# The opening of a two-layer transformer kernel: rotation, second norm and query copies divided anew among three engines

## The edit

x comes in three transfers (two tiles, two, four) in place of two. TensorE's two idle loops have 36 and 28 transposes in place of 56 and 44, and it turns each tile of half 0 as soon as that tile is normalised. The rotation of group 0 is divided: GpSimd does the first half of the rows, VectorE the second; VectorE makes the high part of the key stack, ScalarE that of the query stack. The statistics of half 1 go ahead of the first bias addition; its normalising goes from GpSimd to ScalarE, ahead of step -1. Two query copies (`take_qT(0, 1)` and `take_qT(1, 0)`) go from VectorE to ScalarE. ScalarE splits the second weight piece behind the features of half 0, and runs one small Exp ahead of the first stacks. At the end, GpSimd adds tiles 0 and 1 of each half and VectorE 2 and 3, in place of even and odd.

```diff
-WARM_UP = (14, 11)
+WARM_UP = (9, 7)
...
-            for half in range(2):
-                load(X[:, TPB * half:TPB * (half + 1), :], x[:, TPB * half:TPB * (half + 1), :], x_in[half])
+            for part, tiles in enumerate((slice(0, 2), slice(2, TPB), slice(TPB, TILES))):
+                load(X[:, tiles, :], x[:, tiles, :], x_in[part])
...
             keep_warm(WARM_UP[0])
-            for c in range(CH):
-                norm_to_features(0, 0, c)
+            for t in range(TPB):
+                pe.wait_ge(normed, t + 1)
+                for c in range(CH):
+                    mm = pe.transpose(PS[:, norm_bank(0, 0, c), t * P:(t + 1) * P], XN[:, t, c * P:(c + 1) * P],
+                                      ident[:, :])
+                    if t == TPB - 1:
+                        mm.then_inc(xT_ready, 1)
...
-            def rope(unit):
+            def rope_second_half():
...
+            def split_first_hi():
+
+                dve.wait_ge(rope_done, 2)
+                dve.wait_ge(zeroed, 1)
+                dve.tensor_copy(*k_hi(0, 0)).then_inc(stack_hi, 1)
...
-                    if has_b and u == 3:
+                    if has_b and u == 3 and m + 1:
                         take_qT(m + 1, 1)
...
-                    if has_a and u == FIRST_TURN:
+                    if has_a and u == FIRST_TURN and m + 1:
                         take_qT(m + 2, 0)
...
             for c in range(CH):
                 norm_lo(0, 0, c)
-            for unit in range(2):
-                take_qkv(0, unit)
-            for unit in range(2):
-                rope(unit)
+            dve.wait_ge(x_in[2], 16)
+            for t in tiles_of(1):
+                statistics(t)
+            take_qkv(0, 0)
+            variances(1)
+            take_qkv(0, 1)
+            rope_second_half()
+            split_first_hi()
             split_first_lo()
             take_qT(0, 0)
-            dve.wait_ge(x_in[1], 16)
-            for t in tiles_of(1):
-                statistics(t)
-            variances(1)
             root(0, 1)
+            shift(0, 1)
...
             split_weights(0)
-            split_weights(1)
             for c in range(CH):
                 norm_hi(0, 0, c)
+            split_weights(1)
             split_weights(2)
-            for part in range(2):
-                split_hi(0, part)
+            root(0, 1)
+            act.activation(SD[:, 0:TPB], ident[:, 0:TPB], ACT.Exp)
+            split_hi(0, 0)
             for h in range(2):
                 take_kT(0, h)
-            root(0, 1)
+            for t in tiles_of(1):
+                normalise(0, t)
...
+            pool.wait_ge(rope_in, 16)
+            rope(0)
             split_weights(1)
-            pool.wait_ge(rope_in, 16)
             split_weights(2)
...
-            for tile in range(0, TILES, 2):
-                pool.wait_ge(out_scaled, tile + 1)
-                pool.tensor_tensor(X[:, tile, :], X[:, tile, :], XN[:, tile, :], ALU.add).then_inc(out_ready_even, 1)
+            for half in range(BATCH):
+                for t in range(2):
+                    tile = half * TPB + t
+                    pool.wait_ge(out_scaled, tile + 1)
+                    pool.tensor_tensor(X[:, tile, :], X[:, tile, :], XN[:, tile, :],
+                                       ALU.add).then_inc(out_ready_first, 1)
```

More of the change, by code:

```diff
@@ L81 @@
 NEWTONS = ((1, 0), (3, 0))
-DVE_NORMS, POOL_NORMS = ((0, 0), (1, 1)), ((0, 1), (2, 1))
-ACT_NORMS = ((1, 0), (2, 0), (3, 0), (3, 1))
-SHIFTS = ((2, 0), (3, 1))
+DVE_NORMS, POOL_NORMS = ((0, 0), (1, 1)), ((2, 1),)
+ACT_NORMS = ((0, 1), (1, 0), (2, 0), (3, 0), (3, 1))
+SHIFTS = ((0, 1), (2, 0), (3, 1))
 NORM_AT = (7, 9)
@@ L224, in two_layers @@
         ROUTE = (FIRST, SECOND)
-        x_in = [sem(f"x_in{half}") for half in range(2)]
+        x_in = [sem(f"x_in{part}") for part in range(3)]
         rows_in, tables_in = sem("rows_in"), sem("tables_in")
@@ L266, in two_layers @@
         logits_ready, router_exp, routed = sem("logits_ready"), sem("router_exp"), sem("routed")
-        out_scaled, out_ready, out_ready_even = sem("out_scaled"), sem("out_ready_odd"), sem("out_ready_even")
+        out_scaled = sem("out_scaled")
+        out_ready_first, out_ready_last = sem("out_ready_first"), sem("out_ready_last")
         block = ctx.enter_context(nc.Block())
@@ L316, in rope_sum, with k_hi @@
             return ROPED[s][:, :, rows, :], ROPED[s][:, :, rows, :], ROT[:, :, rows, :], ALU.add
+        def k_hi(layer, s):
+            src = QK[s] if layer else ROPED[s]
+            k2 = KS[s][:, :, :].rearrange("p r (a b d) -> p r a b d", a=2, b=2)[:, :, :, 0, :]
+            return k2, src[:, 1].unsqueeze(2).broadcast_to([P, TPB * HPG, 2, HD])
         def q_lo(layer, s):
@@ L372, in _ @@
                 for j in range(2):
-                    for t, ready in ((0, out_ready_even), (1, out_ready)):
+                    for t in range(2):
                         tile = half * TPB + 2 * j + t
-                        sp.wait_ge(ready, tile // 2 + 1)
+                        sp.wait_ge((out_ready_first, out_ready_last)[j], 2 * half + t + 1)
                         sp.dma_start(out[:, tile, :], X[:, tile, :]).then_inc(out_stored, 16)
@@ L398, in norm_to_features @@
                     if (l, half) in names:
-                        pe.wait_ge(s, names.index((l, half)) + 1)
+                        pe.wait_ge(s, (names.index((l, half)) + 1) * (TPB if names is DVE_NORMS else 1))
                 to_features(half, c, norm_bank(l, half, c))
@@ L801, in normalise @@
                 for t in tiles_of(half):
-                    ins = dve.tensor_scalar(XN[:, t, :], X[:, t, :], MV[:, t, 0:1], RSTD[:, t:t + 1],
-                                            ALU.subtract, ALU.mult)
-                ins.then_inc(normed, 1)
+                    dve.tensor_scalar(XN[:, t, :], X[:, t, :], MV[:, t, 0:1], RSTD[:, t:t + 1],
+                                      ALU.subtract, ALU.mult).then_inc(normed, 1)
             def take_lo(n, half, c, bank):
@@ L824, in take_qkv @@
                     if layer == 0:
-                        need(dve, rope_part, 6 * g - 6)
+                        need(dve, rope_part, 6 * g - 9)
                     if i == 0:
@@ L835, in take_qkv @@
                                   bias.broadcast_to([P, 3, 2, HPG * HD]), ALU.add).then_inc(qkv_taken, 2)
-            def rope(unit):
[L839 to L844, removed]
+            def rope_second_half():
+                rows = slice(2 * HPG, 4 * HPG)
+                dve.wait_ge(rope_in, 16)
+                dve.wait_ge(qkv_taken, 4)
+                own.done(dve.tensor_tensor(*rope_cos(0, rows)))
                 for j in range(2):
-                    dve.tensor_tensor(*rope_sin(0, rows, j)).then_inc(rope_part, 1)
-                dve.wait_ge(rope_part, 3 * unit + 3)
+                    own.done(dve.tensor_tensor(*rope_sin(0, rows, j)))
+                after_own()
                 dve.tensor_tensor(*rope_sum(0, rows)).then_inc(rope_done, 1)
+            def split_first_hi():
+                dve.wait_ge(rope_done, 2)
+                dve.wait_ge(zeroed, 1)
+                dve.tensor_copy(*k_hi(0, 0)).then_inc(stack_hi, 1)
             def split_first_lo():
@@ L1091, in add_output @@
                 dve.wait_ge(out_scaled, tile + 1)
-                dve.tensor_tensor(X[:, tile, :], X[:, tile, :], XN[:, tile, :], ALU.add).then_inc(out_ready, 1)
+                dve.tensor_tensor(X[:, tile, :], X[:, tile, :], XN[:, tile, :], ALU.add).then_inc(out_ready_last, 1)
             def finish(half):
@@ L1100, in finish @@
                     dve.tensor_tensor(XN[:, tile, :], y, DSC[:, :], ALU.mult).then_inc(out_scaled, 1)
-                add_output(half * TPB + 1)
-                add_output(half * TPB + 3)
-            dve.wait_ge(x_in[0], 16)
+                for t in range(2, TPB):
+                    add_output(half * TPB + t)
             for t in tiles_of(0):
+                if t % 2 == 0:
+                    dve.wait_ge(x_in[t // 2], 16)
                 statistics(t)
             variances(0)
-            dve.wait_ge(std_ready, 1)
-            dve.reciprocal(RSTD[:, 0:TPB], SD[:, 0:TPB]).then_inc(rstd_ready, 1)
+            root(0, 0)
             normalise(0, 0)
@@ L1211, in take_kT, with take_qT @@
                 act.copy(KT[g % 2][rows, h, :], PS[rows, (T1, T0)[p], :]).then_inc(kT_taken, 1)
+            def take_qT(g, p):
+                act.wait_ge(qT_ready, 2 * g + p + 1)
+                act.copy(QT[g % 2][:, p, :], PS[:, (T0, T1)[p], :]).then_inc(qT_taken, 1)
             def take_mT(g, p):
@@ L1229, in split_hi @@
                 else:
-                    k2 = KS[s][:, :, :].rearrange("p r (a b d) -> p r a b d", a=2, b=2)[:, :, :, 0, :]
-                    act.copy(k2, src[:, 1].unsqueeze(2).broadcast_to([P, n, 2, HD])).then_inc(stack_hi, 1)
+                    act.copy(*k_hi(layer, s)).then_inc(stack_hi, 1)
             def exponentials(g, u):
```

(18 more changed lines are left out.)

## The program it belongs to

```python
x = x + _L0_attn_ref(_layernorm(x), ...)      # x: 2 sequences x 512 tokens x 256, float32
# in _L0_attn_ref (16 heads of 16):
q = heads(x @ Wq.T + bq); k = heads(x @ Wk.T + bk); v = heads(x @ Wv.T + bv)
q = q * cos + rotate_half(q) * sin
k = k * cos + rotate_half(k) * sin
attn = softmax(einsum('bhqd,bhkd->bhqk', q, k) * scale)
...
x = x + _L0_ffn_ref(_layernorm(x), ...)       # 16 experts, 4 chosen, and a shared one
x = x + _L1_attn_ref(_layernorm(x), ...)      # causal, no rotation
x = x + _L1_ffn_ref(_layernorm(x), ...)       # out = einsum('ti,hi->th', hdn, down_w) * down_s
```

## Baseline

| | |
|---|---|
| median of three runs | 539.68 us (539.58 to 540.94) |
| the profiled execution, its time | 540.91 us |
| its span | 538.9 us |
| busy, share of the span | PE 94%, DVE 66%, ACT 62%, POOL 50% |
| chain of waits, share by engine | PE 81%, DVE 9%, ACT 4%, issue 3%, POOL 2% |
| granted TensorE clock, first six of 40 slices (tenths) | 9 9 7 9 9 9 |
| first key stack cast on ScalarE (L1231) | 21.00 us, for 0.61 us |
| statistics of half 1 on VectorE (L769) | 23.65 us, for 1.40 us in all |
| query copies of step -1 on VectorE (L860) | 29.20 and 38.61 us, 0.68 us each |
| normalising of half 1 on GpSimd (L1506) | 36.69 us, for 4.86 us in all |

### Profiler output for the unedited kernel

The page is one execution under the profiler, slowest core; times in us unless marked ns, Lnnn a source line. Parts: engine busy times, 40 slices in busy tenths (PEclk is TensorE's granted clock), DMA queues, the critical chain, the costliest instruction groups (busy, mean ns, idle before and its releaser), DMA issues.

```text
span 538.9 us, 9546 instructions
## 1 busy us (share of the span) xinstructions
PE 508.3 (94%) x3272; PEld 388.2 (72%) x3272; DVE 353.2 (66%) x963; ACT 334.0 (62%) x615; POOL 270.2 (50%) x313
## 2 busy tenths in 40 slices
PE   7889999999998999999999999889999998799996
PEld 7857656665654478888888988776777686469885
DVE  3697777777786567757666555877777768525242
ACT  4237677778668655564577454357777766776641
POOL 8175444332432156767878687352452313346764
PEclk9979999999999999999999999979999999999999
DMA  7300000000011021332323222100000000012312
GB/s 262 125 1 1 2 11 0 2 1 1 30 30 30 30 56 62 89 91 88 92 85 105 74 89 88 60 0 2 1 2 1 1 2 1 2 30 58 95 53 78
DMA packets 10414, 24.69 MB, mean 46 GB/s; under 512 B 1664, under 2 KB 3200, under 8 KB 10368
## 3 DMA queue, kind: packets, MB, share of 16 engines
q1 hardware_dynamic: 10368, 24.10, 14.4%
HBM read 23.04 MB, written 1.05 MB: 45 GB/s over the span
## 4 chain that ended last, share of the span: by engine, by line
PE 81%; DVE 9%; ACT 4%; issue 3%; POOL 2%; DMA 0%; DVEq 0%; ACTq 0%
PE psum L384 15%; PE psum L386 15%; PE psum L385 14%; PE psum L515 10%; PE psum L538 9%; PE psum L525 8%; PE psum L450 5%; DVE maxes L867 2%; PE psum L390 2%; PE psum L695 2%; ACT probsT L1237 1%; DVE masked_scores L873 1%; PE psum L502 1%; ACT normed L1187 1%; DVE resid L964 1%
## 5 line engine op out<-in xcount | busy, mean ns | idle before, releaser
L1237 ACT ACTIVATE probsT<-psum 128x512 f32<-128x512 f32 (+3 forms) x256 | 128.8, 519 | 65.9 <-PE psum L525 64.2
L1422 POOL TENSOR_TENSOR we_lo<-stage_w,we_hi 128x768 fp32r<-128x768 f32 x46 | 85.3, 1853 | 67.3 <-ACT we_hi L1305 66.9
L515 PE MATMUL psum<-kT,qT 128*128 128x512 f32 (+3 forms) x256 | 107.2, 423 | 11.1 <-DVE maxes L873 4.3
L867 DVE TENSOR_REDUCE maxes<-psum 128x1 f32<-128x512 f32 x128 | 85.6, 685 | 32.9 <-PE psum L515 31.8
L525 PE MATMUL psum<-qT,kT 128*128 128x512 f32 (+3 forms) x256 | 94.7, 380 | 2.0 <-ACT probsT L1237 1.5
L515 PEld LDWEIGHTS psum<-kT,qT 128*128 128x128 f32 x256 | 49.3, 193 | 47.0 <-DVE maxes L867 24.4
L873 DVE CUSTOM_DVE_ANT_0 masked_scores<-psum,causal_mask 128x128 f32<-128x128 f32 (+3 forms) x128 | 60.8, 487 | 25.8 <-PE psum L515 25.5
L384 PE MATMUL psum<-xT_hi,we_hi 128*128 128x512 f32 x184 | 73.7, 401 | 0.0
L386 PE MATMUL psum<-xT_hi,we_lo 128*128 128x512 f32 x184 | 72.6, 395 | 0.0
L385 PE MATMUL psum<-xT_lo,we_hi 128*128 128x512 f32 x184 | 72.4, 393 | 0.0
L1515 POOL TENSOR_TENSOR h_lo<-probsT,h_hi 128x512 fp32r<-128x512 f32 x46 | 59.7, 1298 | 18.3 <-ACT h_hi L1328 18.3
(11 more groups left out here) (184 smaller groups left out, 1032.2 us busy)
## 6 DMA issues: line engine op xcount, KB each, us to landing
stage_w<-in_stream_w SPq DMA_DIRECT2D x46, 384.0 KB, 3.0
stage_qkv<-in_wqkv SPq DMA_DIRECT2D x2, 768.0 KB, 6.4
resid<-in_x SPq DMA_DIRECT2D x2, 512.0 KB, 5.5
out<-resid SPq DMA_DIRECT2D x8, 128.0 KB, 2.0
b_qkv<-in_bqkv SPq DMA_DIRECT2D x2, 384.0 KB, 5.5
stage_wo<-in_wo SPq DMA_DIRECT2D x2, 256.0 KB, 6.5
b_o<-in_bo SPq DMA_DIRECT2D x2, 128.0 KB, 5.5
rope_tables<-in_rope SPq DMA_DIRECT2D x1, 256.0 KB, 8.2
```

The lines of the kernel that those rows point to most:

```text
L515: mm = pe.matmul(PS[:, BANK_S1[u % 2], 0:keys], QT[g % 2][:, h // 2, qt * P:(qt + 1) * P], KT[g % 2][:, h, 0:keys], start=True, stop=True)
L867: dve.tensor_reduce(MX[g % 2][:, h, qt:qt + 1], PS[:, BANK_S1[u % 2], 0:keys], AX.X, ALU.max).then_inc(s1_reduced, 1)
L1237: act.activation(PT[:, u % NRING, q0:SEQ], PS[:, BANK_S2[u % 2], q0:SEQ], ACT.Exp, scale=SCALE).then_inc(exp_done, 1)
L1422: pool.tensor_tensor(WE[n % WRING][1][:, :], stage_w[n % 2][:, :], WE[n % WRING][0][:, :].bitcast(F32), ALU.subtract).then_inc(we_lo, 1)
```

## Measured

The kernel now needs 0.57% more time.

| | before | after |
|---|---|---|
| median | 540.31 us (539.58 to 541.05, 4 runs) | 543.99 us (541.53 to 545.14, 4 runs) |
| the profiled execution, its time and span | 540.91, 538.9 us | 541.53, 539.8 us |
| mean granted clock in that execution | 0.982 | 0.979 |
| granted clock, first six of 40 slices | 9 9 7 9 9 9 | 9 8 7 9 9 9 |
| first exponential of step 0 (ScalarE) | 41.48 us | 41.75 us |

The ratio of after to before is 1.0057, with a 95% interval of 1.0038 to 1.0076: slower by about 3 us, where about 5 us less were forecast (534.6 us). The profiled execution of after is the quickest of its four.

The account below looks back on a forecast made before the run. The prediction took TensorE to bound the body (81% of the chain of waits), behind a serial opening. Savings of about 6 us, less 1 us for the clock, gave 534.6 us, range 532.4 to 537.2 us.

Parts of the forecast that it names:

- the second one: First rotation on VectorE, ending at 20.44 us: GpSimd on one half saves about 1.4 us, side-by-side stack casts another 0.5 us.
- The casts: Opening, after the rotation: the two stack casts side by side save another 0.5 us.
- 1 us off for the clock: Between the shorter idle loop and the projection, little TensorE work may lower its clock: 1 us taken off the gain.
- The prediction's own case against itself: Clock halves ahead of the first projection through most of step -1, cancelling the gain, near 540.5 us; no separate chance given.
- The start of the projection: First projection on TensorE: bound by the weights' cast and feature copies, starting near 12.4 us, 1.7 us earlier.
- The first idle loop: Start of the opening on TensorE: with 36 transposes the loop ends near 8.5 us instead of 11.61 us.
- The earlier statistics: VectorE between first scores and first maxima: taking the statistics in an earlier gap saves about 1.4 us.
- the query copies: Step -1, bound by VectorE's maxima: two query copies of 0.68 us leaving VectorE save about 1 us.
- should reach the end nearly whole: Opening, one serial chain ahead of the TensorE-bound body: the time it gives up reaches the kernel's end almost undiminished.
- the 6 us of the sum: Whole opening: all the savings together come to about 6 us, before 1 us is taken off for the clock.
- The last sums: End of the kernel: their new pairing moves the last store hardly at all.
- GpSimd's freed normalising: Opening: the normalising taken off GpSimd was not on the chain.

## Looking back

### Why the prediction failed

**The main cause.** The change lets VectorE's half of the first rotation run beside GpSimd's two weight splits, and VectorE stands still until each split has ended; behind that stall TensorE's clock falls. The step of the prediction that failed is the second one: GpSimd was to take one half of the rotation and save 1.4 us, with another 0.5 us from making the two stack casts side by side. From the end of the first projection to the end of the first low parts it took 5.4 us before (16.99 to 22.41 us) and 7.5 us after (15.64 to 23.15 us): 2.1 us lost where 1.9 us were to be won. The casts did their part (from the rotation's end to the low parts 0.72 us, 1.24 us before); the rotation did not. One rotated product took 2.70 us in place of at most 0.48 us, and the sum 1.37 in place of 0.42 us. With the splits held back until the stacks were written, and nothing else changed, the kernel took 539.1 us instead of 543.4 us. With the collision alone put into the kernel before, its rotation took 6.25 us instead of 2.87 us and the kernel 544.9 us instead of 540.5 us. The prediction looked only at GpSimd's half of the rotation as a neighbour, and put no price on that; it did not ask what GpSimd does next, with the splits moved behind that half.

The 1.4 us were too high even without the splits. With the splits held and the clock kept up ahead of the projection, the stretch from VectorE's second bias addition to the rotation's end took 2.57 us (15.94 to 18.51 us) against 3.34 us before (17.10 to 20.44 us), 0.8 us less. GpSimd's half made two of VectorE's operations beside it 0.6 us longer.

The Trainium skill, "SBUF — State Buffer", section "SBUF: two separate sides", states that VectorE and GpSimd share one pair of ports to SBUF as an exclusive lock, held for a whole instruction, and that a VectorE operation with two inputs in SBUF needs it against a GpSimd one that reads SBUF. The trace agrees: the two operations end 0.14 and 0.28 us after the splits they met, while the bias addition, one of whose inputs is in PSUM, took 0.55 us beside GpSimd's rotation and 0.56 us without.

**The clock, in size.** The prediction took 1 us off for the clock, in the stretch between the first idle loop and the projection. That stretch does fall to half clock in some executions: in the trace with a longer second loop the projection took 5.4 us instead of 2.9 us. Filling it moved the ratio to the kernel before only from 1.0052 to 1.0036, with intervals that overlap. Another part stands behind the stall: TensorE, with its second loop over at 18.70 us, was idle for 4.50 us and then granted 0.50 to 0.73 of its clock from 24 to 30 us, whereas before the gap was 0.67 us. How long this lasts, and what work the next half-clock stretch falls on, differs between executions, by 1.5 us at 54 us in two of them. The prediction's own case against itself, that the clock falls ahead of the projection, named the clock and missed the stall. With 36 transposes more in the second loop, and the stall still there in its trace, the kernel took 542.1 us: keeping the clock up gave back 1.4 us, taking the stall away 4.3 us. The Trainium skill, "TensorE: Matmul & The Clock Gate", section "What's actually happening", states that the clock has two levels, half after idling and full when busy; the rows, 1.00 and 0.50 with means between in windows that hold a change, agree.

**The start of the projection, mis-sized.** It was to come 1.7 us earlier and came 1.35 us earlier. The prediction held that the cast of the weights binds it. In the first trace of the changed kernel that cast began at 10.18 us and in the second at 9.32 us, and the projection started at 12.74 us in both. What binds it is the turn of the features and their high and low copies: from the first high copy to the projection it took 2.00 us (10.74 to 12.74 us), as before (12.08 to 14.09 us). The first idle loop, put at 8.5 us, ended at 9.46 us, which cost nothing: where it ended at 8.71 us (splits held), the projection started at 12.75 us.

**The earlier statistics and the query copies, partly right.** Taking the statistics of half 1 earlier was to bring the first maxima 1.4 us closer to the stacks; they came 0.75 us closer (2.87 us in place of 3.62 us after the low parts), since the turns and the first score now ran at half clock (1.27 and 0.77 us, against 0.90 and 0.47 us). Moving two query copies off VectorE was to shorten step -1 by about 1 us; from the first maxima to the first exponential it took 15.73 us, against 15.45 us. VectorE's maxima do not bind it alone: TensorE was granted 0.50 to 0.73 of its clock from 24 to 30 us and 0.50 from 36 to 42 us.

**That a gain in the opening "should reach the end nearly whole".** It does not. With the splits held back and the gap filled, the first maxima came 3.4 us earlier than before, the first exponential 2.0 us and the first feature of the second half 0.3 us earlier in the traced execution, and over all executions the ratio was 0.9978. With the splits out of the way, though held at some cost, the rest of the change was worth about 1.2 us (0.0022 of 540.9 us), not the 6 us of the sum.

**What was right.** The last sums move nothing, and GpSimd's freed normalising of 4.86 us was not on the chain.

**What stays open.** How the loss divides between the stalled rotation and the clock behind it was bounded, not settled: 4.3 us go with the stall and the clock that falls behind it, 1.4 us come back when the clock alone is kept up; four of the ten executions with the longer loop even took 540.5 to 540.7 us, and none of these was traced. Nor is there a trace of an execution of the changed kernel at a mean clock below 0.979; for its slower ones only the trace with the filled gap, at 0.973, stands in.

### What to carry to other kernels

Before handing GpSimd a part of VectorE's work, follow GpSimd's queue past that part: here a long split behind it held up VectorE's operations with two SBUF inputs until it had ended, and a reordering can bring two such stretches together that were apart. Shorten an idle loop that keeps TensorE's clock up only once the chain behind it is known to be short, since a new stall then costs a second time at half clock. A gain of a few us ahead of a stretch that runs at half clock can shrink on the way, as one of 3.4 us did here to 0.3 us (that the half clock is the reason is argued, not shown); judge it some steps later, not at the point where it is made.

### What the runs showed of the hardware that was not expected

- A VectorE operation of 4 elements a partition can wait as long as a big one: 0.79 us instead of 0.20 us beside GpSimd's clearing of a buffer (writes only), and 1.29 us instead of 0.16 us beside the weight split.
- VectorE lost once for each GpSimd instruction, not once for all: in the trace after, one product waited for the first split, the sum behind it for the second; with the collision put into the kernel before, the two products of one pair waited for one split each (2.72 and 1.36 us).
- The executions of one program stand at distinct levels of mean granted clock, 0.979, 0.976, 0.973 and 0.970 with 541.7, 543.5, 543.8 and 544.9 us; the kernel before, with its longer idle loops and no such gap, was at 0.982 to 0.985 in 21 executions, yet took 540.2 to 542.4 us at 0.982 alone.
